# Attention inputs kept on chip across a stage boundary, and a 42-row matmul tail stacked into 128 rows

## The diff under test

There are four parts.

1. The values, the keys of the first key head and the queries of the first four rounds stay in on-chip memory from projection to attention. The projection moves the rotated parts there by DMA from tile to tile; the other queries and the keys of the second head still go through DRAM ("late" loads). Identity and masks are loaded during the projection. The loop over chunks is unrolled.
2. At the start of attention the row of ones that the keys carry is no longer filled by 16 ScalarE copies: GpSimd fills it for the first head during the projection and for the second after round 8. The block of zeros that blanks the sorted rows shrinks from 16 rows to one, read again and again by the DMA.
3. The expert stage uses the identity and the ln2 weights that are already on chip in place of two loads at its start.
4. In the 42-row tail of an expert, the high part of the product stands in rows 0 to 41 and the low part in rows 64 to 105 of one tile, with the down weights laid out in both places (MR is 42, BOTH is 64 + MR, MF is 5). Two matmuls of 128 rows then give all of what took three of 42 rows. VectorE computes the tail product twice (once for each place), and takes the low part in two operations, not one.

```diff
-                    chunk(pair * 2 + b, b, pair, False)
-            for b in range(2):
-                chunk(NC - 2 + b, b, NC // 2 - 1, b == 1)
+            for c in range(NC):
+                chunk(c, c % 2, c == NC - 1)
+
+        def moves(c):
+
+            return (6 if c < EARLY else 2) + 2 + 5
+
+        def moved_before(c):
+
+            return 16 * sum(moves(k) for k in range(c % 2, c, 2))
 
...
             def load_trig(c, b):
                 sp.dma_start(trig[b][:], io["trig"][:, :, bass.ds(c * CH, CH)]).then_inc(trig_in[b], 16)
 
-            def chunk(c, b, pair, last):
+            def chunk(c, b, last):
                 if not last:
                     sp.wait_ge(tb_done, c * 3)
                     sp.wait_ge(ta_done, c * 3)
                     load_trig(c + 1, 1 - b)
...
                 for j in range(3):
                     sp.wait_ge(rh_done, c * 3 + (j + 1))
                     sp.wait_ge(rl_done, c * 3 + (j + 1))
-                    to, row = ("q", j * P) if j < 2 else ("k", 0)
-                    sp.dma_start(io[to + "_high"][row:row + P, at], rh[b][:, j, :].bitcast(F32)).then_inc(moved[b], 16)
-                    sp.dma_start(io[to + "_low"][row:row + P, at], rl[b][:, j, :].bitcast(F32)).then_inc(moved[b], 16)
-                sp.wait_ge(vh_done, c + 1)
-                sp.wait_ge(vl_done, c + 1)
-                tiles = bass.ds(c * TPC, TPC)
-                for g in range(KV):
-                    sp.dma_start(io["va"][g, :, tiles, :], va[:, tiles, g, :].bitcast(F32)).then_inc(stored, 16)
+                    if j == 0 and c < EARLY:
+                        for w in range(2):
+                            n, head = 2 * c + w, slice(w * D, (w + 1) * D)
+                            sp.dma_start(keep.qa[n][0:D, :].bitcast(F32), high[head, 0, :].bitcast(F32)).then_inc(moved[b], 16)
+                            sp.dma_start(keep.qa[n][D:P, :].bitcast(F32), high[head, 0, :].bitcast(F32)).then_inc(moved[b], 16)
+                            sp.dma_start(keep.qb[n][0:D, :].bitcast(F32), low[head, 0, :].bitcast(F32)).then_inc(moved[b], 16)
+                    elif j < 2:
+                        sp.dma_start(io["q_high"][j * P:(j + 1) * P, at], high[:, j, :].bitcast(F32)).then_inc(moved[b], 16)
+                        sp.dma_start(io["q_low"][j * P:(j + 1) * P, at], low[:, j, :].bitcast(F32)).then_inc(moved[b], 16)
+                    else:
+                        sp.dma_start(keep.ks0[0:D, at].bitcast(F32), high[0:D, 2, :].bitcast(F32)).then_inc(moved[b], 16)
+                        sp.dma_start(keep.ks0[D:P, at].bitcast(F32), low[0:D, 2, :].bitcast(F32)).then_inc(moved[b], 16)
+                        sp.dma_start(keep.kb0[0:D, at].bitcast(F32), high[0:D, 2, :].bitcast(F32)).then_inc(moved[b], 16)
+                        sp.dma_start(io["k_high"][D:P, at], high[D:P, 2, :].bitcast(F32)).then_inc(moved[b], 16)
+                        sp.dma_start(io["k_low"][D:P, at], low[D:P, 2, :].bitcast(F32)).then_inc(moved[b], 16)
...
                 of = slice(*PIECES_X[q])
                 sp.dma_start(y[:, of, :], io["out"][0:N, :].rearrange("(t p) f -> p t f", p=P)[:, of, :]).then_inc(x1_in[q], 16)
                 if q == 0:
-                    sp.dma_start(raw[:], io["w_qkv"].rearrange("(k p) o -> p k o", p=P)).then_inc(loaded, 16)
+                    sp.dma_start(raw, io["w_qkv"].rearrange("(k p) o -> p k o", p=P)).then_inc(loaded, 16)
                     sp.dma_start(ln1[:], io["ln1"]).then_inc(loaded, 16)
                     sp.dma_start(ident[:], io["ident"]).then_inc(loaded, 16)
             load_trig(0, 0)
-            sp.wait_ge(ones_set, 2)
             run(sp, chunk)
...
             for b in range(2):
-                sp.wait_ge(moved[b], 16 * MOVES * (NC // 2))
-            sp.wait_ge(stored, 16 * KV * NC)
+                sp.wait_ge(moved[b], moved_before(NC + b))
 
         @block.gpsimd
         def _(pool):
             pool.memset(va[:, :, :, D:DA].bitcast(F32), 1.0).then_inc(ones_set, 1)
             pool.memset(va[:, :, :, DA + D:VW].bitcast(F32), 0.0).then_inc(ones_set, 1)
             pool.wait_ge(ones_set, 2)
+            pool.memset(keep.kb0[D:DA, :].bitcast(F32), 1.0).then_inc(ones_set, 1)
+            for tile, name in ((keep.identb, "ident"), (keep.late_k, "late_k"), (keep.late_q, "late_q")):
+                pool.dma_start(tile[:], io[name]).then_inc(late_in, 16)
+            pool.wait_ge(ones_set, 3)
+            pool.wait_ge(late_in, 48)
 
         @block.scalar
         def _(act):
...
         m = Pool(nc, ctx)
-        identb = m.sb("sa_identb", [P, P], BF16)
-        ident = m.sb("sa_ident", [P, P])
-        late_k = m.sb("sa_late_k", [P, P], BF16)
-        late_q = m.sb("sa_late_q", [P, P], BF16)
-        onesf = m.sb("sa_onesf", [P, P])
+        identb, ident, late_k, late_q = keep.identb, keep.ident, keep.late_k, keep.late_q
         ones = m.sb("sa_ones", [P, DA], F32R)
-        zeros = m.sb("sa_zeros", [P, BLANK // P * RW])
-        ks = [m.sb(f"sa_ks{g}", [P, N], F32R) for g in range(KV)]
-        kb = [m.sb(f"sa_kb{g}", [DA, N], F32R) for g in range(KV)]
-        va = [m.sb(f"sa_va{g}", [P, NT, VW], F32R) for g in range(KV)]
-        qa = [m.sb(f"sa_qa{b}", [P, CH], F32R) for b in range(QB)]
-        qb = [m.sb(f"sa_qb{b}", [DA, CH], F32R) for b in range(QB)]
+        zeros = m.sb("sa_zeros", [P, RW])
+        ks = [keep.ks0, m.sb("sa_ks1", [P, N], F32R)]
+        kb = [keep.kb0, m.sb("sa_kb1", [DA, N], F32R)]
+        va = [keep.va[:, :, g, :] for g in range(KV)]
+        EARLY = len(keep.qa)
+        qa = keep.qa + [m.sb(f"sa_qa{b}", [P, CH], F32R) for b in range(EARLY, QB)]
+        qb = keep.qb + [m.sb(f"sa_qb{b}", [DA, CH], F32R) for b in range(EARLY, QB)]
         mx = [m.sb(f"sa_mx{b}", [P, TPC, NC]) for b in range(2)]
         m4 = [m.sb(f"sa_m4{b}", [P, TPC]) for b in range(2)]
...
-            load_q(0)
-            load_kv(0, 0)
-            sp.dma_start(ident[:], io["ident"]).then_inc(const_in, 16)
-            load_q(1)
-            load_q(2)
-            load_kv(0, 1)
-            for n in range(3, QB):
+            for n in range(EARLY, QB):
                 load_q(n)
-            for w in range(2, len(PIECES_KV)):
-                load_kv(0, w)
             for n, (g, c, b) in enumerate(ROUNDS):
                 if n == 4:
                     for w in range(len(PIECES_KV)):
-                        load_kv(1, w)
+                        load_k(w)
                 sp.wait_ge(y_done, n + 1)
                 col = (2 * g + b) * D
...
                 if n == PREFETCHED_AT:
-                    for tile, name in ((keep.ident, "ident"), (keep.wr, "w_r"), (keep.wo, "w_o"), (keep.ln2, "ln2"), (keep.plan, "plan")):
+                    for tile, name in ((keep.wr, "w_r"), (keep.wo, "w_o"), (keep.ln2, "ln2"), (keep.plan, "plan")):
                         src = io[name].rearrange("(k p) o -> p k o", p=P) if name in ("w_r", "w_o") else io[name]
                         sp.dma_start(tile[:], src).then_inc(keep.loaded, 16)
                     for i in range(3):
...
-            for n in range(2):
+            pool.wait_ge(ones_set, 1)
+            for n in range(R):
                 diagonals(n)
-            for n in range(2, R):
-                diagonals(n)
+                if n == ONES_AFTER:
+                    pool.wait_ge(diag_done, TPC * (n + 1))
+                    pool.memset(kb[1][D:DA, :].bitcast(F32), 1.0).then_inc(kb_set, 1)
+                    pool.wait_ge(kb_set, 1)
 
         @block.tensor
         def _(pe):
-            pe.wait_ge(const_in, 16)
-            pe.wait_ge(cast_in, 48)
-            pe.wait_ge(ones_set, 3)
...
                 if f == begin[n]:
-                    pe.wait_ge(q_in[n % QB], 48 * (n // QB + 1))
-                    for w, (lo, hi) in enumerate(PIECES_KV):
-                        if lo <= c:
-                            pe.wait_ge(kv_in[g][w], 64)
+                    if n >= EARLY:
+                        pe.wait_ge(q_in[n % QB], 48 * (n // QB + (1 if n % QB >= EARLY else 0)))
+                    if g == 1:
+                        pe.wait_ge(kb_set, 1)
+                        for w, (lo, hi) in enumerate(PIECES_KV):
+                            if lo <= c:
+                                pe.wait_ge(k_in[w], 48)
                 if f >= 2:
                     pe.wait_ge(part_max[f % 2], f // 2)
...
-            act.wait_ge(ones_set, 1)
-            act.activation(ones[:], onesf[:, 0:DA], ACT.Copy).then_inc(ones_set, 1)
-            for g in range(KV):
-                for k in range(N // CH):
-                    last = act.activation(kb[g][D:DA, k * CH:(k + 1) * CH].rearrange("o (a b) -> o a b", b=P),
-                                          spread(onesf[D:DA, :], 1, TPC), ACT.Copy)
-            last.then_inc(ones_set, 1)
-
             def keep_shift(n):
...
-
-        @block.sync
-        def _(sp):
-            sp.dma_start(ident[:], io["ident"]).then_inc(loaded, 16)
```

(96 more changed lines are left out.)

12 lines of the change are left out of this document (3 added, 9 removed).

## The computation

```python
# x: (4096, 256); first a graph attention layer adds to x, then:
h = rmsnorm(layernorm(x), ln1_w)
q = rope(h @ wq.T)   # 4 heads of 64
k = rope(h @ wk.T)   # 2 heads of 64, each for two heads of q
v = h @ wv.T         # 2 heads of 64
scores = causal(q @ k.T / 8)                 # 4096 x 4096 per head
z = layernorm(x) + (softmax(scores) @ v) @ wo.T
flat = rmsnorm(z, ln2_w)
weights = top2(softmax(flat @ router_w.T))   # of 8 experts
for e in range(8):                           # hidden size 682 = 5*128 + 42
    hh = silu(flat @ w1[e].T) * (flat @ w3[e].T)
    out += weights[:, e:e+1] * (hh @ w2[e].T)
x = x + z + out
```

## The kernel as it stood

| | |
|---|---|
| time of the profiled execution | 2574.28 us |
| span in its profile | 2572.5 us |
| mean granted TensorE clock | 0.946 |
| TensorE matmul busy | 2271.2 us (88%) |
| VectorE busy | 2117.1 us (82%) |
| ScalarE busy | 1928.3 us (75%) |
| GpSimd busy | 402.6 us (16%) |
| DMA, mean | 106 GB/s |

### One profiled run, no edit

How to read it: one execution, slowest core, us unless ns; L and a number is a source line. 1 busy time by engine, 2 the same in 40 slices (tenths; PEclk the granted TensorE clock), 3 DMA queues, 4 the chain that set the end, 5 groups by cost and what they waited for, 6 DMA issues and landing times. The chain is left out here.

```text
span 2572.5 us, 46373 instructions
## 1 busy us (share of the span) xinstructions
PE 2271.2 (88%) x17567; PEld 1943.9 (76%) x17567; DVE 2117.1 (82%) x3633; ACT 1928.3 (75%) x3308; POOL 402.6 (16%) x446
## 2 busy tenths in 40 slices
PE   6379999999999859599999999999974499999997
PEld 5379999999999848466666666666653399999997
DVE  4889999999999967588999988888758277777775
ACT  2589999999999635477888888888866267666674
POOL 0000000000000000100000000000117445554443
PEclk8789999999999979799999999999986699999999
DMA  6013233324312057640222121222123856666663
GB/s 157 2 50 76 54 72 79 67 55 95 66 45 55 9 163 208 172 121 17 85 84 85 43 85 43 85 85 93 46 77 105 229 177 214 214 205 198 202 210 98
DMA packets 110020, 271.78 MB, mean 106 GB/s; under 512 B 27808, under 2 KB 72864, under 8 KB 98016
## 3 DMA queue, kind: packets, MB, share of 16 engines
q0 software_dynamic: 33072, 153.41, 21.9%
q1 hardware_dynamic: 76720, 115.27, 14.7%
HBM read 218.66 MB, written 83.67 MB: 118 GB/s over the span
## 5 line engine op out<-in xcount | busy, mean ns | idle before, releaser
L530 ACT ACTIVATE ga_above<-ga_s1b,s 128x512 bf16<-128x512 f32 x1024 | 635.8, 709 | 39.4 <-DVE ga_pos L601 32.9
L507 PE MATMUL ga_acc<-ge,ga_pos 128*128 128x195 bf16 x4096 | 393.4, 249 | 75.9 <-DVE ga_pos L601 72.6
L1203 DVE TENSOR_REDUCE sa_mx<-sa_ps_n 128x1 f32<-128x512 f32 (+2 forms) x576 | 369.1, 645 | 106.1 <-PE sa_ps_n L1086 60.2
L507 PEld LDWEIGHTS ga_acc<-ge,ga_pos 128*128 128x128 bf16 x4096 | 352.6, 98 | 79.1 <-DVE ga_pos L601 74.6
L507 PE MATMUL ga_acc<-gf,ga_neg 128*128 128x195 bf16 x4096 | 393.7, 249 | 14.7 <-DVE ga_neg L607 14.6
L1187 ACT ACTIVATE sa_ps_s<-sa_ps_s 128x512 f32<-128x512 f32 (+1 forms) x576 | 316.3, 549 | 116.9 <-PE sa_ps_s L1107 93.6
L1226 DVE TENSOR_TENSOR sa_pl<-sa_ps_s,sa_ph 128x512 fp32r<-128x512 f32 (+1 forms) x576 | 365.0, 636 | 10.5 <-ACT sa_ph L1195 9.8
L507 PEld LDWEIGHTS ga_acc<-gf,ga_neg 128*128 128x128 bf16 x4096 | 349.3, 98 | 27.5 <-DVE ga_neg L607 24.3
L1195 ACT ACTIVATE sa_ph<-sa_ps_s 128x512 fp32r<-128x512 f32 (+1 forms) x576 | 323.6, 562 | 16.9
L601 DVE TENSOR_TENSOR ga_pos<-ga_above,edge 128x2048 bf16<-128x2048 bf16 x216 | 261.9, 1213 | 8.1 <-ACT ga_above L530 7.3
L607 DVE TENSOR_TENSOR ga_neg<-ga_pos,edge 128x2048 bf16<-128x2048 bf16 x216 | 261.8, 1212 | 0.0
(11 more groups left out here) (311 smaller groups left out, 4855.7 us busy)
## 6 DMA issues: line engine op xcount, KB each, us to landing
sorted_rows<-sa_zeros SPq DMA_DIRECT2D x16, 2120.0 KB, 7.6
edge<-adj POOLq DMA_DIRECT2D x27, 1024.0 KB, 8.0
ga_s1b<-s_rows SPq DMA_DIRECT2D x32, 256.0 KB, 4.5
sa_qa<-q_high SPq DMA_DIRECT2D x64, 128.0 KB, 3.3
ga_edge<-adj POOLq DMA_DIRECT2D x5, 1024.0 KB, 9.5
va<-pq_va SPq DMA_DIRECT2D x16, 260.0 KB, 5.4
gp_space<-x SPq DMA_DIRECT2D x8, 512.0 KB, 4.4
ga_out<-x SPq DMA_DIRECT2D x8, 512.0 KB, 4.1
```

Of the source, the lines that this page charges most:

```text
L507: last = pe.matmul(acc[h % 2][:, it * 512 + r * GW:it * 512 + (r + 1) * GW], mask[:, n % MASKS, j, it * P:(it + 1) * P], g[:, jt * H + h, ...
L530: last = act.activation(above[quad % ABOVES][:, j, :], s1b[:, h, :], ACT.Relu, bias=keep.s[:, QUAD * n + j, 0, h:h + 1])
L1203: dve.tensor_reduce(mx[n % 2][:, it, kc:kc + 1], ps_n[f % 2][:, 0:cols], AX.X, ALU.max).then_inc(part_max[f % 2], 1)
```

## Forecast, written ahead of the run

The prediction took TensorE to set the pace of the expert stage. Its terms, 15 (tail) + 8 (attention start) + 1 (projection) + 2 (expert start), gave 26 us, from 2576.9 to 2551 us, range 2541 to 2561.

## Timing with the edit

Faster: a run takes 0.73% less time than it did.

The kernel after the change takes 2558.37 us (median of 4 runs, 2555.36 to 2559.21) beside 2576.7 us for the one before on the same chip: the ratio is 0.9927 (95% interval 0.991 to 0.9943), 18.3 us less. The profiled execution took 2555.36 us, with a span of 2553.6 us.

What follows compares the result with a forecast made beforehand.

Steps and rivals of the forecast that it cites:

- the term of the tail: Expert tail: four 128-row matmuls in place of six short ones save 0.39 us in each of 39 slots, about 15 us.
- the forecast's picture of the stage: Expert stage: TensorE sets the pace, busy 448 of 460 us; what leaves its stream comes off the end.
- the two dearer first steps of the tail: Expert tail: they go with the short rows; four matmuls of 128 rows run at the common distance, 0.127 us.
- The strongest way to the other side: Expert tail: longer VectorE chain reaches `down` late, 1.2 us in each of 39 slots, 47 us, 2598 us; slower: chance 0.03.
- Start of attention: Attention's start: TensorE no longer waits for the row of ones, starts about 1 us into the block, 8 us less.
- all that follows moves with it: First rounds of attention: a chain on TensorE that moves with its earlier start, within the 8 us.
- The block of zeros: Blanking in attention: one row of zeros makes smaller DMA pieces where the DMA has room; given nothing.
- Projection: Projection's end: two value stores go, five smaller key transfers come; with the unrolled loop, 1 us less.
- Attention from the first to the last diagonals: Attention's rounds: no term of their own; the blanking's smaller DMA pieces were given nothing.
- Expert start and routing: Start of the expert stage: without two loads TensorE starts right away, bounded by the memset ahead of ScalarE, 2 us less.

## Looking back

### Why the prediction was right, and which terms were off

The time was forecast as 2551 us, 26 us less, and 2558.4 us came, 18.3 us less. The time lies in the stated range, 2541 to 2561 us, and the direction and the main cause were right. Two stretches went the other way, though, and in the term of the tail two errors offset each other.

**The main cause is the expert tail.** With the stacked tail alone the kernel took 2560.27 us beside 2576.02 us, 15.8 us less (ratio 0.994, 0.9924 to 0.9957); with everything but the tail it was 2.9 us faster than before. The forecast was that four matmuls of full height in place of six short ones save 0.39 us in each of 39 slots, 15 us, since TensorE sets the pace of the stage. Measured, a steady slot went from 13.36 to 12.94 us, and 36 of them did: 36 times 0.42 us are 15 us. The first three slots together took 46.08 us before and 46.01 us after. TensorE waits there for gathered rows (6.2 and 8.5 us), and the sum of the three lies between 44.3 and 46.8 us in the kernels that were run, so that whether the tail saves anything there can't be told.

TensorE does not set the pace of the whole slot, which is where the forecast's picture of the stage was wrong. One stretch of each slot belongs to a chain on ScalarE and VectorE, which begins with the slot's last down matmul:

```profile
2298.10 0.84 ACT L1907 ACTIVATE ex_out<-ex_ps_o,ex_share 128x256 f32<-128x256 f32 x2 [2.23 <-PE ex_ps_o L1852]
...
2302.47 0.35 PE L635 MATMUL ex_ps_g<-ex_xh,expert_high 128*128 128x256 f32 x1 [0.42 <-issue]
```

ScalarE waits for that matmul, copies the slot's result out, splits the next rows and applies silu; it then makes the high part of the next weights (up to 2301.11) while VectorE makes the product (up to 2301.10). VectorE makes the low part of the weights (2301.14 to 2302.37), and with it the next up matmul can start. From the start of the last down matmul to the start of that up matmul it is 4.68 us before (2296.37 to 2301.05) and 4.69 us after (2297.78 to 2302.47), and between 4.67 and 4.70 us in every steady slot of all the kernels that were run. TensorE stood ahead of that matmul for 9.8 us in all before and for 15.1 us after. So only what is saved ahead of the chain counts: from the last full-height matmul to the last of the tail it was 0.90 us before (2308.83 to 2309.73) and is 0.46 us after (2297.32 to 2297.78). The pause that the short tail had before the transposes (0.21 us from matmul to matmul, now 0.12) became idle time. That the forecast's 0.39 us came so close has a share of luck: it left out the longer step ahead of the first short matmul (0.21 us, 2308.83 to 2309.04, where two full ones are 0.12 us apart), and it counted the pause behind the last one as a gain.

**About half of the tail's gain is the height, not the count.** The forecast assumed that the two dearer first steps of the tail go with the short rows and go away, which is right. With six matmuls as before but of 128 rows, most of them zero, the kernel was 7.4 us faster (ratio 0.9974, 0.9963 to 0.9986); the other 8 us come from two matmuls fewer. The trace shows the step: the first weight load of 42 rows starts 0.32 us after the one ahead of it, and 0.11 us when it has 128 rows. The Trainium skill, in "TensorEngine Tiling (Array Packing)", Key Properties, says that changing the tiling mode drains TensorE. The trace fits that, if 42 rows count as another mode than 128, which no run here shows; attention's steps between 65 and 128 rows show no such pause (a 65-row matmul 0.24 us behind the start of a 128-row one, as between equals).

**VectorE's longer tail does no harm.** The strongest way to the other side was that VectorE's tail, with the product made twice and the low part in two operations, comes too late for the down matmul, 47 us in all. VectorE's share in the expert stage rose from 74% to 81%, and the down matmuls waited for the low parts once, for 1.1 us (0.5 us before): two units of work ahead cover it.

**Start of attention: 8 us forecast, 8.9 us at the first matmul, 3.5 us of that lost at once.** The forecast was that TensorE starts about 1 us into the block and that all that follows moves with it. The first matmul came 0.2 us after its block began, not 9.1 us. Behind it the chain does not simply move, which is the step that failed. GpSimd makes the diagonals with tensor_scalar, for the first time in this stage, and does not start before 7.1 us from its memset; before, it had waited 11 us for the maxima anyway. With one tensor_scalar run during the projection the diagonals started 0.17 us after the maxima, and TensorE's wait for diagonals in all rounds fell from 8.8 to 5.1 us. The Trainium skill, in "GPSIMD Engine Reference", Instruction dispatch, says that the first call of a freshly loaded kernel costs about 6 us with no instruction to see in the profile. It says so of code loaded at run time; the trace shows 7.1 us for an ordinary operation, and that an early first call removes it.

The block of zeros has a part in this start that the forecast, which gave it nothing, did not see. Before, VectorE filled 16 rows in 3.59 us while ScalarE was still filling the ones; with one row it takes 0.28 us. With 16 rows in the new kernel VectorE's maxima come 3.5 us later behind the first matmul, and the diagonals wait for them (0.2 us behind them, and 7.4 us behind GpSimd's memset). By these times either of the two, VectorE's long memset or GpSimd's first call, would have held the diagonals about as late without the other.

**Projection: 1 us less forecast, 3.2 us more measured.** The step that failed is that an unrolled loop is at least as fast. With nothing but the loop unrolled, the kernel was 3.6 us slower (ratio 1.0015, 1.0005 to 1.0024). In the loop a chunk takes 12.66 us, in straight code 12.93 us. TensorE stands ahead of the first matmul of a chunk for 0.4 to 0.5 us in the loop and for 0.8 us in straight code; its first weight load comes 0.06 us after VectorE has freed the bank in the loop (960.23 to 960.29), and 0.23 us in straight code (958.90 to 959.13). What holds it there the traces do not tell. TensorE is then busy 12.2 us of 13 and not 12.5. The granted clock also fell to 0.5 (1.2 GHz) twice in the middle of the stage, for 3.4 us each time and at the price of 1.6 and 1.9 us of chunk time; before, it stayed at 1.00 in these chunks. The other kernels with straight code had one to three such drops, so this part is not the same in each.

**Attention from the first to the last diagonals: no change forecast, 3.2 us more measured.** Of this, 1.1 us fall in rounds 1 to 3, at half clock, and can't be put down to the change: with the tail alone, whose attention is that of before, the same rounds took 1.4 us more than in the profile of before. Another 1.9 us are lost evenly from round 8 to round 24. They come with the attention stage of the change, as four kernels show that have it (1.8 to 1.9 us lost, 0.2 to 0.5 us in three that do not), and not with the small pieces of the zeros, as their undoing shows. TensorE has no more idle time there, its matmuls are a little further apart: in rounds 9 to 24 552.43 us for 2,614 of them, 550.55 before. About 1.1 us of it lie at two steps: the 351 from the 128-row score matmul to the 65-row one behind it take 82.8 us (82.0 to 82.2 in the kernels with the old stage), and the 306 from a value matmul to the 128-row score matmul 72.3 us (71.8 to 72.0). The steps between two value matmuls take 163.8 us, where the old stage has 163.4 to 163.7, so that the values of both heads in one tile are hardly the cause. Which part of the stage's change is, keys and queries kept on chip, where the tiles lie or the ones filled by GpSimd, was not tried and stays open.

**Expert start and routing: 2 us forecast, 3.5 us measured,** 2.2 us of them the missing loads (TensorE starts 0.04 us after the stage, not 2.25 us). Where the other 1.3 us between the last diagonals and the experts come from was not looked into.

The sum from the measured rows: 14.7 (experts) + 3.5 (routing and expert start) + 7.4 (projection's end to first diagonals) - 3.2 (projection) - 3.2 (attention) - 0.3 (end), 18.9 us between the two profiles. Everything but the tail gained 2.9 us in all: most of the 7.4 us at the border of projection and attention was given back on both sides of it.

### What to carry to other kernels

Look at the heights of matmuls before their number: a short remainder between full ones can cost more by its step than by itself, and padding it with zeros to 128 rows is one line (here 7.4 us for 39 slots); stacking two products into the free rows pays the rest. When a wait at the start of a stage is removed, read what the other engines did under its cover: a first call of an operation, a load, a memset. An engine that is 97% busy over a stage can still stand once in each period for a chain of the others, so count a saving only over the part of the period, and over the periods, in which that engine is the last one.

### What the runs showed of the hardware

- GpSimd's first tensor_scalar started 7.1 us after the memset ahead of it, with its input ready 3.5 us before; after an early first call 0.17 us after its input.
- A weight load of 42 rows behind one of 128 rows started 0.32 us after it, 0.11 us when both had 128 rows.
- In straight code TensorE's first weight load of a chunk came 0.23 us after VectorE had freed the bank, in the loop of before 0.06 us; a chunk took 12.93 us in place of 12.66. In five kernels with straight code the granted clock fell to its lower level for 3.4 us one to three times in the middle of the stage; in the chunks of the loop it did not in three kernels.
- The DMA's blanking in pieces of 1,060 bytes landed in 12.9 us, in pieces of 16,960 bytes in 7.5 us, and rounds 8 to 24 of attention, in which it ran, took no less with the large pieces.
- A VectorE memset of 128x4240 float32 took 3.59 us, one of 128x265 0.28 us.
